# Gate and alpha-beta evacuations ahead of the copy of the transposed input, layer norm behind the rotations, in the fourth to sixth bodies

### What does this kernel compute?

```python
x = L0_attn_hidden                                   # (16, 256, 128)
xn = _layernorm(x, axis=-1)
s = _L0_attn_ref(xn, ...)                            # the recurrent layer
g = _silu(_L0_ffn_ref(xn, w_gate, w_up, w_down))     # block-quantized FFN
return x + s * g
...
ctrl = hidden @ W_ctrl + b_ctrl      # gates, angles, candidate, q, k, v, alpha, beta, output gate
q = heads(_dwconv_silu(q_in, qconv_w)); k = ...; v = ...
upd = sigmoid(ug_in); ret = 1.0 - upd; cand = silu(cand_in)
alpha = sigmoid(a_in); beta = sigmoid(be_in)
def step(carry, x):                  # scanned over the 256 time steps
    vp = einsum('bpi,pij->bpj', vec.reshape(b, D // 2, 2), W_block)
    rot = stack([x1 * ca - x2 * sa, x1 * sa + x2 * ca], axis=-1).reshape(b, D)
    vec_new = u * rot + r * c
    delta = vt - einsum('bhij,bhi->bhj', St, kt)
    S_new = at * St + bt * (kt * delta)
    read = einsum('bhij,bhi->bhj', S_new, qt)
```

### What does the change do?

In the bodies c = 3 to 6, ACT's list is reordered. The evacuations of gates and alpha-beta rows stand in front of the copy of the transposed input, and the layer norm's last step stands behind the rotations' evacuation. Body 6 has none of the moved pieces, and body 5 has no layer norm, so three bodies differ (the fourth, fifth and sixth). The pieces themselves and the other engines' lists are as before.

```diff
@@ -1372,13 +1372,14 @@
                         norms_sqrt(nxt2)
                     if has(c, -2):
                         vec_scale(prv2)
-                    if has(c, 3):
-                        ln_normal(nxt3)
-                    copy_xqt(nxt)
                     if has(c, 2):
                         evac_gates(nxt2)
                         evac_ab(nxt2)
+                    copy_xqt(nxt)
+                    if has(c, 2):
                         evac_rotations(nxt2)
+                    if has(c, 3):
+                        ln_normal(nxt3)
                     if has(c, 2):
                         load_keys(nxt, 0)
                         out_gate(nxt)
```

### What did one profiled run look like?

The page is one execution under the profiler, slowest core; times in us unless marked ns, Lnnn a source line. Parts: engine busy times, 40 slices in busy tenths (PEclk is TensorE's granted clock), DMA queues, the critical chain, the costliest instruction groups (busy, mean ns, idle before and its releaser), DMA issues.

```text
span 489.9 us, 6240 instructions
## 1 busy us (share of the span) xinstructions
PE 386.6 (79%) x1377; PEld 234.2 (48%) x1377; DVE 440.6 (90%) x1689; ACT 278.2 (57%) x571; POOL 359.1 (73%) x290
## 2 busy tenths in 40 slices
PE   6879788878897797885957998789778487585966
PEld 2244236354543354562444646464555164264845
DVE  5889999999994997949999999899997999999994
ACT  4376993885698258854595368554654235243411
POOL 3643529929779949798699967897798859967742
PEclk9988998969985998899888995789758655675795
DMA  5233835331942096068404841183405610301143
GB/s 126 35 74 87 172 61 127 69 63 34 210 86 48 6 227 118 1 145 179 81 16 105 186 107 24 44 181 89 86 1 136 134 23 0 87 22 21 45 107 86
DMA packets 158250, 42.20 MB, mean 86 GB/s; under 512 B 141379, under 2 KB 156163, under 8 KB 158214
## 3 DMA queue, kind: packets, MB, share of 16 engines
q1 hardware_dynamic: 156390, 41.36, 40.0%
q10 hardware_dynamic: 1824, 0.46, 0.4%
HBM read 22.40 MB, written 19.14 MB: 85 GB/s over the span
## 4 chain that ended last, share of the span: by engine, by line
DVE 36%; PE 25%; POOL 14%; ACT 13%; issue 6%; DMA 4%; ACTq 1%; SPq 0%; POOLq 0%; DVEq 0%
DVE R L1523 7%; PE PJ L2003 6%; DVE S L1712 4%; DVE MP L1687 4%; POOL PQ L653 4%; DVE D_B L1702 4%; DVE D_B L1694 4%; PE PJ L2015 3%; DVE VP L1631 3%; DVE D_B L1638 3%; POOL ZR L728 2%; PE GATE_B L2041 2%; DVE S L1723 2%; PE T_B L2065 2%; DVE HID L1482 1%
## 5 line engine op out<-in xcount | busy, mean ns | idle before, releaser
L2003 PE MATMUL PJ<-XC,w_tap 128*128 128x512 f32 x184 | 91.4, 642 | 5.4 <-ACT XC L958 3.3
L653 POOL TENSOR_TENSOR PQ<-S,Q 128x2048 f32<-128x2048 f32 (+5 forms) x26 | 72.8, 2830 | 1.7 <-DVE S L1723 1.7
L1687 DVE TENSOR_TENSOR MP<-S,K_B 128x256 f32<-128x256 f32 x128 | 53.6, 419 | 8.1 <-ACT K_B L1101 4.8
L2003 PEld LDWEIGHTS PJ<-XC,w_tap 128*128 128x128 f32 x184 | 37.1, 206 | 49.5 <-issue 44.5
L1712 DVE SCALAR_TENSOR_TENSOR S<-S,GA,D_B 128x64 f32<-128x64 f32 x256 | 59.4, 274 | 0.3
L1631 DVE TENSOR_TENSOR VP<-LB,D_B 128x48 f32<-128x48 f32 x256 | 58.0, 227 | 0.7 <-DMA LB<-z_scratch 0.6
L1702 DVE TENSOR_TENSOR D_B<-K_B,DT 128x256 f32<-128x256 f32 x128 | 54.1, 423 | 1.2
L1694 DVE TENSOR_REDUCE D_B<-MP 128x32 f32<-128x256 f32 x128 | 53.5, 418 | 0.3
L1638 DVE TENSOR_REDUCE D_B<-VP 128x16 f32<-128x48 f32 x256 | 51.7, 202 | 0.1
L1523 DVE TENSOR_REDUCE R<-PQ 128x256 f32<-128x2048 f32 (+3 forms) x16 | 35.4, 2218 | 7.2 <-POOL PQ L653 7.2
L2098 PE MATMUL UP_B<-w_gu,XQT 128*128 128x352 f32 x60 | 26.1, 518 | 18.7 <-DVE HID L1482 18.4
(11 more groups left out here) (273 smaller groups left out, 992.3 us busy)
## 6 DMA issues: line engine op xcount, KB each, us to landing
z_scratch<-ZR SPq DMA_DIRECT2D x8, 768.0 KB, 4.6
LB<-z_scratch SPq DMA_DIRECT2D x8, 768.0 KB, 6.5
OC<-reads_scratch SPq DMA_DIRECT2D x16, 256.0 KB, 3.3
qk_scratch<-ZQ SPq DMA_DIRECT2D x7, 512.0 KB, 3.8
LB<-qk_scratch SPq DMA_DIRECT2D x7, 512.0 KB, 4.3
v_scratch<-ZV SPq DMA_DIRECT2D x8, 256.0 KB, 3.3
LB<-v_scratch SPq DMA_DIRECT2D x8, 256.0 KB, 3.4
reads_scratch<-VH SPq DMA_DIRECT2D x8, 256.0 KB, 3.3
```

The costliest lines, as they stand in the source:

```text
L653: g.tensor_tensor(PQ[x][:, m0:m1, :, 0:HD].rearrange("q m (h j) i -> q (m h) j i", j=HD), S[:, slot:slot + n].rearrange("q m h j i -> q (m ...
L1687: v.tensor_tensor(MP[:, :, :, :, :], bcast(S[:, slot], 1, 2), bcast(keys[:, 0:2, :].rearrange("q x (h i) -> q x h i", i=HD), 3, HD), MUL). ...
L2003: ins = mm(o, w_tap[:, (TAP_OF if c else TAP_OF0)[u], j, :], XC[:, :, j:j + CT], start=(j == 0), stop=(j == TAPS - 1))
```

### What were the times without the change?

| what | value |
|---|---|
| median of 3 runs | 491.12 us (489.3 to 492.65) |
| profiled execution | 491.67 us, its span 489.9 us |
| DVE busy | 440.6 us (90%) |
| PE busy | 386.6 us (79%) |
| POOL busy | 359.1 us (73%) |
| ACT busy | 278.2 us (57%) |
| chain that ended last | DVE 36%, PE 25%, POOL 14%, ACT 13%, issue 6% |
| mean granted TensorE clock | 0.815 of full speed |

### What was expected?

VectorE (DVE) was taken to bound the changed bodies; shorter waits for keys and products, 0.96 + 0.63 + 0.7 + 1.0 = 3.3 us, of which 3 us should reach the end, gave 488.1 us, range 485.6 to 491.2.

### What happened to the run time?

The edit saved 1.1% of the run time.

| what | before | after |
|---|---|---|
| median | 490.73 us (4 runs, 489.3 to 492.65) | 485.05 us (4 runs, 484.71 to 486.01) |
| ratio | | 0.9885, 95% interval 0.9847 to 0.9923 |
| profiled execution, its span | 491.67 us, 489.9 us | 485.01 us, 483.2 us |
| DVE busy | 440.6 us (90%) | 442.8 us (92%) |
| mean granted TensorE clock | 0.815 | 0.81 |

The account below looks back on a forecast made before the run.

Parts of the forecast that it names:

- mechanism: Fourth to sixth bodies' ends: gates evacuated earlier, so rotations, keys and GpSimd's products come earlier and VectorE waits less; 3 us.
- That leaves 1.07 us for the fourth's; there I take it as the bare handover: Fourth body's end: 1.07 us taken as the floor; fifth's 2.03 and sixth's 1.70 us fall to it, gaining 0.96 and 0.63.
- There I take it as the bare handover and gain nothing: Fourth body's end: the 1.07 us wait for the keys was expected to stay, with no gain there.
- The products: VectorE's next wait for GpSimd's products (0.99 us) shrinks: about 0.7 us for the fifth body, up to 1.0 for the sixth.
- The fear: Fourth and fifth bodies: the layer norm behind the rotations pushes the keys back by 1.66 us in each, 3.3 us in all.
- the slower side: Rotations late or slower, layer norm delaying keys in the fourth and fifth bodies: 494.4 us; chance of over 1% slower 0.05.
- what the forecast had put at 3.2: Fifth body's end: rotations start when the transposition ends, near 309.1 us, 3.2 us earlier than before.

Follow-up runs that it names:

- second set: The whole change run again, unedited, beside the kernel before: 485.5 us (12 runs) against 488.77 us (23 runs), ratio 0.9957.
- set of 31: The unchanged kernel before, run 31 times beside the follow-up kernels such as gates moved alone and layer norm moved alone: median 489.17 us.

### Why was the prediction wrong?

The forecast was 488.1 us, range 485.6 to 491.2, most likely within 1%. Measured were 485.05 us, a gain of 5.7 us where 3 were forecast: direction and mechanism were right, the gain forecast was about half of the one measured.

**The main cause of the outcome.** In the old order ScalarE could evacuate the gates only after the copy of the transposed input, which waited for TensorE: at the fifth body's end the gates' matmuls had ended at 292.0 us, and their evacuation began at 310.98 us. In the new order it began at 304.87 us; 2.2 of these 6.1 us are what ScalarE was ahead by then, the other 3.9 us are the reordering (the layer norm's 1.7, the wait of 1.8 and the copy's 0.6 us, which overlap a little, no longer stand in front). The rotations, the keys' copy and GpSimd's scaling follow it, and VectorE, busy 90% of the time, lost its waits on them. Between 240 us and the eighth body's start the two traces differ by 5.57 us, 3.69 of it at the two body starts that waited for the keys and 1.88 at the waits for GpSimd's products. With the gates moved alone the kernel took 485.68 us and VectorE's waits for the keys were gone; with the layer norm moved alone it took 490.76 us and the wait for the keys at the fifth body's end grew to 3.60 us; the kernel before took 489.17 us beside both. Whether ending the wait for TensorE does as much with ScalarE's list left in the old order stays open: with TensorE's transposition moved ahead of the final sum the kernel took 485.75 us, beside 488.77 us for the kernel before, but in its trace the clock at the fifth body's end was the high one, at which the old order would not have waited there either.

**The step that failed: "That leaves 1.07 us for the fourth's; there I take it as the bare handover".** Of the 4.8 us in three waits for the keys, 2.03 and 1.70 us were placed, and the rest, 1.07 us, was put at the fourth body's end and taken as a cost that every hand-over of the keys from ScalarE to VectorE has. The third wait is elsewhere, in the middle of the fourth body (1.03 us before VectorE's product with the keys at 240.63 us). At the fourth body's end VectorE did not wait for the keys in that trace, so the floor was zero; after the change the copy fits between VectorE's last use of the keys' bank, ended at 313.04 us, and its next need at 314.08 us. Subtracting 1.07 us twice took 2.1 us off the sum. Without that it is 2.03 + 1.70 + 0.7 + 1.0 = 5.4 us, against 5.57 in the traces.

**The products: right.** 0.7 and up to 1.0 us were expected for the shorter waits on GpSimd; 0.75 and 1.13 us were measured. That both paths had to move is shown too: with only the keys copied earlier, in the fifth and sixth bodies, the kernel took 491.48 us, beside 489.17 us for the kernel before, and VectorE waited 1.09 and 2.29 us for the products and 1.48 us for ScalarE's FFN gate (SG) in place of the waits for the keys.

**"There I take it as the bare handover and gain nothing" at the fourth body's end: true of the execution profiled, wrong for others.** With the old order kept in that body alone the kernel took 487.4 us, and VectorE took 2.1 us longer than with the whole change from the middle of the fourth body to the eighth. In its trace TensorE had the clock at 0.50 before that body's end, where the trace of the kernel before had 0.91, and VectorE waited 1.00 us for the keys and 1.00 us for the products; a second trace with the old order in that body and the clock at 0.50 has 2.04 and 1.00 us. That it is the clock which makes the difference rests on these three traces. One profile cannot show a wait that only some executions have.

**The layer norm.** The prediction counted its 1.66 us among what stood ahead of the rotations and feared it in front of the keys. In the new order its place cost nothing: with the layer norm left ahead of the gates the kernel took 485.68 us, since the keys' copy would wait for VectorE anyway, and behind the rotations it ends at 312.25 us (310.61 + 1.64), 0.8 us before VectorE frees the bank. The fear was sound where the gates stay behind the copy of the transposed input: there the layer norm's move raised the wait for the keys from 2.03 to 3.60 us.

**What the slower side said.** It needed rotations that run late or slower. They took 3.45 us against 3.68 at the fifth body's end and began 5.7 us earlier. TensorE reached the transposition 2.2 us earlier, 1.15 of them from ahead of the change; the other 3.5 us are what the forecast had put at 3.2. So it did not happen.

**How large the gain is.** By the medians of the first set it is 5.7 us, by those of the second 3.3 us, and by the second set's ratio, 0.9957 (0.9926 to 0.9989), 2.1 us. That the second set lies near the 3 us forecast does not bear the sum out: it was made for an execution with all the waits, and there the traces differ by 5.57 us. The kernel before ranges over 9.6 us in 58 runs, the changed one over 5.0 in 16, and the fastest run of the kernel before (483.06 us) is as fast as any of the changed one (484.08). The four runs of the kernel before in the first set all took 489.3 us or more; in the second, seven of 23 took less than 486 us, so a part of the first set's 5.7 us may be the luck of four runs. That the seven are executions in which the clock is high at the ends of the bodies agrees with the mean clocks in that set (0.819 to 0.830 against 0.797 to 0.818), less so with those of a set of 31, where the two groups overlap; none of them was profiled, so it is argued and not shown. The 1.16 us by which the changed kernel's trace is ahead before the change acts are not its doing: up to there the lists are the same. Nearly all of them lie in the middle of the fourth body, where three of the eight traces taken wait 1.0 us for the keys and five don't. In the three TensorE's granted clock from 235 to 240 us was 0.77, 0.87 and 0.87, in the five 1.00.

### What carries over to other kernels?

In an engine that works strictly through a list, a piece that is ready must not stand behind a piece that waits for another engine, above all if a third engine hangs on it; look for the bracket in front of the waiting piece and ask what ready work stands behind it. Locate each wait of a summed row in time before its remainder is used as a floor. Where two paths bind within a microsecond of each other, move the piece that both hang on, and run more than a few executions: an order that leaves slack at the lower clock may also narrow the spread, as it did here in the one set where both kernels ran ten times or more.

### What did the runs show of the hardware?

In these traces TensorE's clock reached the time of a kernel that VectorE bounds, through a wait two engines away. The same eight matmuls of the final sum and the same transposition took 2.08 + 1.06 us at a granted clock of 0.50 and 1.16 + 0.60 us at 1.00, at the same place of the same list. ScalarE's copy of the transposition (XQT) waited 1.79 us for them at the low clock and not at all at the high one, and VectorE then waited 1.00 us for the keys at the low clock and not at all at the high one. The Trainium skill, "TensorE: Matmul & The Clock Gate", section "What's actually happening", says that a gate passes half or all of TensorE's pulses by how busy it has been; the trace agrees as to the two levels (0.50 and 1.00 of 2.4 GHz; a value between them, as the 0.91 from 250 to 255 us of the kernel before, is a mean over a stretch that holds 1.00 from 252.3 to 254.0 us). No run here tests what sets the level.

ScalarE did not pass ready work round a waiting copy: in the trace of the kernel before the gates' evacuation began only behind XQT's copy (309.07 us), though its matmuls had ended at 292.0 us, 17 us before that copy. By the Trainium skill, the same page, section "Architectural detail: the array is 16× 32×32, not 1× 128×128", ScalarE's queue is strictly first in, first out, and the trace agrees.
